# A sort whose addition of rank columns writes int32 itself, without a separate conversion

## The chip, the cores and the metric

The kernel runs on one core of a Trainium2 chip. The metric is the device time in microseconds of one execution. The core's engines are TensorE (matrix products; PE in the profile, PEld for its weight loads), VectorE (DVE), ScalarE (ACT), GpSimd (POOL) and SyncE (SP, which here only issues transfers). "DVEq" and the like are an engine's instruction queue, which handles waits and registers ahead of the engine.

## The reference

The program is one layer of a graph network followed by a mixture of experts, on 12500 nodes of 256 features, with 212500 weighted edges and 8 experts of which each node takes 2:

```python
edge_index = jnp.stack([src, dst])
x = x + gnn(layernorm(x), edge_index, edge_weight, W, b)      # gnn: out[src] += weight * (H @ W)[dst], plus b
x = x + ffn(layernorm(x))                                     # ffn: top 2 of 8 experts, gelu, weighted sum
```

## The kernel before

The sum over edges needs the edges of each tile of 125 nodes together. The kernel therefore begins with a sort: it puts every edge into the list of its tile (100 tiles). Then comes the stage that gathers, for each tile, the feature rows of its listed edges, sums them with one-hot products on TensorE, and runs router and experts behind that.

The sort takes the edges as 1661 columns of 128, in 32 rounds (ROUNDS) of 52 columns (RC). Rounds 0 to 24 also carry the feature work, one slab of 500 nodes each: normalize, transpose, multiply by W, store to `features`. Rounds 25 to 31 carry only the sort. Rounds 2 to 23 and 26 to 29 are written as two hardware loops of two rounds a turn; the others are written out.

One round on VectorE is the function `sort_round(k, s, first, last, feat)`. Each edge needs its rank among the edges of the same tile, so far in this round. TensorE makes counts of ranks in PSUM, packed four tiles to a number, six bits each (function `before` on TensorE). On VectorE then:

- line 757 multiplies the counts by the one-hot `eq4`, into `prod` (52 columns of 26 numbers);
- line 699 (`ranks_wanted`) prepares the next round's `eq4`;
- line 762 adds each group of 26 numbers of `prod`, which leaves one number per edge, in `word_f`, float32;
- line 705 (`ranks_weighted`) prepares `ohp` of the next round;
- line 766 converts `word_f` to whole numbers in `word_of`, int32;
- line 738 (`stats0`, four instructions, only with feature work) takes statistics of a slab;
- line 770 shifts `word_of` right by the edge's own `shift`, and line 778 masks six bits of it; lines 774 and 779 build the one-hot of the tile between them;
- line 783 copies the digits as bf16, line 744 (`means0`) aggregates statistics, line 787 compares with the slot numbers, and lines 793 and 795 multiply two record words into `M`.

When `M` is there, TensorE multiplies it with the tile's one-hot (`place`, line 1319), ScalarE copies the result out (`lists_out`, lines 1132 to 1138), and GpSimd appends it to the lists in memory with an indirect transfer (line 543), four times a round. With the last append done, SyncE loads the lists, VectorE decodes them (lines 880 to 886), and GpSimd begins its 1800 gathers of feature rows (line 590).

Each engine takes its instructions in order. Waits are semaphores: an instruction bumps one when it has ended (`then_inc`), and `wait_ge` holds the engine's queue until it has a value. `s_prod` says that the products are there, `s_word_f` that the sums are, `s_word` that the converted numbers are. Line 770 waits for `s_word`, in the round with feature work behind line 738 and in the others directly behind line 766. In the last round line 705 is left out, as there is no next round.

Buffers of the sort are cut one after another out of one region `U` by `carve`; `word_f` (52 words) lies ahead of `word_of`, the digits, `Wg`, two bf16 matrices, `counts` and the four `listed` buffers.

Of the kernel before, what the change touches and what calls it, by code (L numbers as in the profile page):

```python
# [6 lines left out]
f32 = mybir.dt.float32  # L7
bf16 = mybir.dt.bfloat16
i32 = mybir.dt.int32
ALU = mybir.AluOpType  # L10
ACT = mybir.ActivationFunctionType
AX = mybir.AxisListType
# [45 lines left out]
def carve(region, parts):  # L58

    at, views = 0, []  # L60
    for shape, dt in parts:
        words = ceil_div(int(mybir.dt.size(dt)) * _prod(shape), 4)
        v = region[:, at:at + words]
        if dt != f32:
            v = v.bitcast(dt)
        v = v[:, 0:_prod(shape)]
        if len(shape) == 2:
            v = v.rearrange("p (a b) -> p a b", a=shape[0])
        if len(shape) == 3:
            v = v.rearrange("p (a b c) -> p a b c", a=shape[0], b=shape[1])  # L70
        views.append(v)
        at += words
    assert at <= region.shape[1], (at, region.shape)
    return views


def gnn_moe(nc, x, src, dst, edge_weight, gnn_W, gnn_b, gamma, beta, Wr, br, W1, b1_cols, W2, b2, out):
# [19 lines left out]
    RC = BC * SUBS  # L97
# [15 lines left out]
    SL = 40  # L113
    MW = 2 * SL + 1
# [41 lines left out]
    with ctx:  # L156
# [6 lines left out]
        def sem2(name):  # L163
# [4 lines left out]
        sums = nc.dram_tensor("sums", [(NOBUCKET + 1) * P, D], f32, kind="Internal").ap()  # L168
# [21 lines left out]


        (xin_a, xin_b, xn0, xT0_a, xT0_b, hw_a, hw_b, src_raw, dst_raw, w_raw, word0, word1, spare, shift, hi, hi4, weight, iota_hi,
         iota_4, slot_no, eq4_a, eq4_b, ohp, prod, oh_a, oh_b, at_slot, M, word_f, word_of, digit_up, digit_of, slot_of,
         Wg, lower_bf, ones_bf, counts, *listed) = carve(U, [
            ((T0, D), f32), ((T0, D), f32), ((T0, D), f32), ((T0, R0), f32), ((T0, R0), f32), ((2, D), f32), ((2, D), f32),
            ((COLS + 1,), i32), ((COLS + 1,), i32), ((COLS + 1,), f32), ((EC,), i32), ((EC,), i32), ((EC,), i32),
            ((EC,), i32), ((EC, 2), bf16), ((EC, 2), bf16), ((EC, 2), bf16), ((TILES,), bf16), ((HB_,), bf16),
            ((RC, SL), bf16), ((RC, HB_), bf16), ((RC, HB_), bf16), ((RC, HB_), bf16), ((RC, HB_), f32), ((RC, TILES), bf16), ((RC, TILES), bf16),
            ((RC, SL), bf16), ((RC, MW), f32), ((RC,), f32), ((RC,), i32), ((RC,), i32), ((RC,), i32), ((RC, 2), bf16),
            ((KD, D), f32), ((P,), bf16), ((P,), bf16), ((ROUNDS * SUBS,), f32), *[((4 * SL,), bf16)] * 4])  # L200
        xin, xn0 = (xin_a[0:R0, :, :], xin_b[0:R0, :, :]), xn0[0:R0, :, :]
        xT0, hw_sb, oh = (xT0_a, xT0_b), (hw_a[0:R0, :, :], hw_b[0:R0, :, :]), (oh_a, oh_b)
# [5 lines left out]
        def in_pairs(z):  # L208
            return z.rearrange("p c (h f) -> p c h f", f=2)
# [46 lines left out]

        s_dve, s_pool = sem("s_dve"), sem("s_pool")

        (s_ready, s_digits, s_spread, s_eq4, s_ohp, s_before, s_prod, s_word_f, s_word, s_digit_up, s_digit, s_slot_of, s_oh, s_at, s_m1, s_m, s_main, s_lists,
         s_room) = map(sem, (  # L260
             "s_ready s_digits s_spread s_eq4 s_ohp s_before s_prod s_word_f s_word s_digit_up s_digit s_slot_of s_oh s_at s_m1 s_m s_main s_lists "
             "s_room").split())
        s_list_st = [sem(f"s_list_st{s}") for s in range(LB)]

# [389 lines left out]
        def _(dve):  # L654
            v = nc.vector
# [40 lines left out]
            def ranks_wanted(k, s):  # L696

                cols = bass.ds(k * RC, RC)
                v.tensor_tensor(in_pairs(eq4[s]), hi4[:, cols, None, :].broadcast_to([P, RC, HB_ // 2, 2]),
                                iota_42[:, None, :, :].broadcast_to([P, RC, HB_ // 2, 2]), ALU.is_equal).then_inc(s_eq4, 1)  # L700

            def ranks_weighted(k, s):
                cols = bass.ds(k * RC, RC)
                dve.wait_ge(s_eq4, k + 1)
                v.tensor_tensor(in_pairs(ohp), in_pairs(eq4[s]), weight[:, cols, None, :].broadcast_to([P, RC, HB_ // 2, 2]),  # L705
                                ALU.mult).then_inc(s_ohp, 1)
# [27 lines left out]
            def stats0(i, h):  # L734

                dve.wait_ge(s_xin[h], (i - h) * 8 + 16)
                for t in range(T0):
                    last = v.bn_stats(stt0[:, 6 * t:6 * t + 6], xin[h][:, t, :])  # L738
                last.then_inc(s_stat0, 1)

            def means0(i):
                hold(dve, s_stat0, i + 1)
                for t in range(T0):
                    last = v.bn_aggr(mv0[:, 2 * t:2 * t + 2], stt0[:, 6 * t:6 * t + 6])
                last.then_inc(s_var0, 1)

            def scales0(i):

                dve.wait_ge(s_std0, i + 1)
                step(v.reciprocal(rs0, rs0))  # L750
                v.scalar_tensor_tensor(nb0, mv0[:, 0:2 * T0:2], -1.0, rs0, ALU.mult, ALU.mult).then_inc(s_rs0, 1)

            def sort_round(k, s, first, last, feat):

                cols = bass.ds(k * RC, RC)
                dve.wait_ge(s_before, k * SUBS + SUBS)
                v.tensor_tensor(prod.rearrange("p (s c) b -> p s (c b)", s=BANKS), ps[:, 0:BANKS, 0:XW],  # L757
                                eq4[s].rearrange("p (s c) b -> p s (c b)", s=BANKS), ALU.mult).then_inc(s_prod, 1)
                if not last:
                    ranks_wanted(k + 1, 1 - s)  # L760
                dve.wait_ge(s_prod, k + 1)
                v.tensor_reduce(word_f, prod, AX.X, ALU.add).then_inc(s_word_f, 1)  # L762
                if not last:
                    ranks_weighted(k + 1, 1 - s)
                dve.wait_ge(s_word_f, k + 1)
                v.tensor_copy(word_of, word_f).then_inc(s_word, 1)
                if feat:
                    stats0(k, s)
                dve.wait_ge(s_word, k + 1)
                v.tensor_tensor(digit_up, word_of, shift[:, cols], ALU.arith_shift_right).then_inc(s_digit_up, 1)  # L770
                if not first:

                    dve.wait_ge(s_main, k * SUBS - SUBS)
                v.tensor_tensor(in_pairs(oh[s][:, 0:RC // 2, :]),
                                hi[:, bass.ds(k * RC, RC // 2), None, :].broadcast_to([P, RC // 2, TILES // 2, 2]),
                                iota_hi2[:, None, :, :].broadcast_to([P, RC // 2, TILES // 2, 2]), ALU.is_equal)
                dve.wait_ge(s_digit_up, k + 1)
                v.tensor_single_scalar(digit_of, digit_up, 63, ALU.bitwise_and).then_inc(s_digit, 1)
                v.tensor_tensor(in_pairs(oh[s][:, RC // 2:RC, :]),
                                hi[:, bass.ds(k * RC + RC // 2, RC // 2), None, :].broadcast_to([P, RC // 2, TILES // 2, 2]),  # L780
                                iota_hi2[:, None, :, :].broadcast_to([P, RC // 2, TILES // 2, 2]), ALU.is_equal).then_inc(s_oh, 1)
                dve.wait_ge(s_digit, k + 1)
                v.tensor_copy(slot_of, digit_of[:, :, None].broadcast_to([P, RC, 2])).then_inc(s_slot_of, 1)
                if feat:
                    means0(k)
                dve.wait_ge(s_slot_of, k + 1)
                v.tensor_tensor(in_pairs(at_slot), slot_no2, slot_of[:, :, None, :].broadcast_to([P, RC, SL // 2, 2]),  # L787
                                ALU.is_equal).then_inc(s_at, 1)
                dve.wait_ge(s_at, k + 1)
                if not first:  # L790

                    dve.wait_ge(s_main, k * SUBS)
                v.tensor_tensor(M[:, :, 0:SL], at_slot, words_f[0][:, cols, None].broadcast_to([P, RC, SL]),  # L793
                                ALU.mult).then_inc(s_m1, 1)
                v.tensor_tensor(M[:, :, SL:2 * SL], at_slot, words_f[1][:, cols, None].broadcast_to([P, RC, SL]),  # L795
                                ALU.mult).then_inc(s_m, 1)
                if feat:
                    scales0(k)

            assert ROUNDS0 % 2 == 1 and ROUNDS0 + 3 < ROUNDS and SUBS == 4  # L800
            FP = ROUNDS0 // 2
            sort_round(0, 0, True, False, True)
            dve.wait_ge(s_spread, 3)
            sort_round(1, 1, False, False, True)
            with dve.Fori(1, FP) as i:
                step.enter(i, 1, 2)
                sort_round(i * 2, 0, False, False, True)
                sort_round(i * 2 + 1, 1, False, False, True)
# [730 lines left out]
```

## Time and profile before

| | |
|---|---|
| median of 3 runs | 3354.65 us (3353.11 to 3359.55) |
| the profiled execution | 3354.13 us |
| its span, first to last instruction | 3352.2 us |
| mean granted TensorE clock | 0.885 of 2.4 GHz |
| busy: PE, DVE, ACT, POOL | 2514.0, 1712.9, 789.9, 2305.7 us |

The profile is of one execution. A record of an instruction has a start and a length; on VectorE the next record often starts before the one ahead has ended, so the distance from start to start says what an instruction costs in a series. "Idle before" is the time in which an engine had no instruction, with what released it. "Issue" as a releaser means that the engine waited for nothing that the profile shows.

### The profile page before, as it was taken

How to read it: one execution, taken by the hardware profiler on the slowest of the kernel's cores; microseconds unless marked ns; L12 is line 12 of the kernel's file. 1: busy time of each engine (PE TensorE's matmuls, PEld its weight loads, DVE VectorE, ACT ScalarE, POOL GpSimd, SP SyncE). 2: the span in 40 equal slices, each digit the busy share in tenths (PEclk: the TensorE clock that was granted, in tenths of full speed). 3: DMA queues.
4: the chain of work that ended last, by engine and by line, in shares of the span. 5: the costliest groups of instructions: out<-in, count | busy, mean ns of one | idle time of the engine just before them, and what ended most of it. 6: DMA issues, size and time to landing. Idle time of an engine off the chain costs nothing.

```text
span 3352.2 us, 43592 instructions
## 1 busy us (share of the span) xinstructions
PE 2514.0 (75%) x13522; PEld 2154.1 (64%) x13522; DVE 1712.9 (51%) x4604; ACT 789.9 (24%) x1743; POOL 2305.7 (69%) x2344
## 2 busy tenths in 40 slices
PE   5888873454459875798948898399884999599895
PEld 4777762343347764677737777377773877487774
DVE  9999993434334453344533445234452355434444
ACT  3444420000012121222212222022220222123331
POOL 2333345777777777777777777777777777776776
PEclk8999996776689887899978999699996999899998
DMA  4555613444345454555545555455554655455897
GB/s 133 172 181 169 197 30 101 143 143 142 110 138 163 142 150 130 145 156 165 156 132 157 151 157 164 125 161 160 157 155 124 174 162 161 141 164 164 268 280 237
DMA packets 357080, 524.58 MB, mean 156 GB/s; under 512 B 66893, under 2 KB 282789, under 8 KB 356901
## 3 DMA queue, kind: packets, MB, share of 16 engines
q0 software_dynamic: 109696, 292.63, 29.9%
q1 hardware_dynamic: 193927, 177.88, 17.1%
q10 hardware_dynamic: 53278, 51.87, 4.7%
q8 instruction: 89, 1.46, 0.2%
q14 instruction: 90, 0.74, 0.1%
HBM read 372.91 MB, written 149.24 MB: 156 GB/s over the span
## 4 chain that ended last, share of the span: by engine, by line
POOL 54%; issue 24%; DVE 10%; PE 8%; DMA 2%; SPq 1%; ACT 0%; ACTq 0%; DVEq 0%; POOLq 0%
POOL U L590 48%; POOL expert_in L601 5%; PE ps L1467 3%; PE ps L1454 3%; DVE U L795 2%; DMA U<-expert_in 1%; PE ps L1404 1%; DVE U L787 1%; DVE small L738 1%; DVE U L705 1%; DVE U L1062 1%; DVE U L757 0%; DVE U L793 0%; POOL U L629 0%; DVE U L762 0%
## 5 line engine op out<-in xcount | busy, mean ns | idle before, releaser
L590 POOL DMA_INDIRECT U<-features,U x1800 | 1731.4, 962 | 556.6 <-issue 547.7
L1404 PE MATMUL ps<-U 128*125 128x256 f32 x3600 | 923.3, 422 | 604.3 <-DMA U<-features,U 604.3
L1404 PEld LDWEIGHTS ps<-U 128*125 128x125 f32 x3600 | 756.7, 212 | 758.1 <-DMA U<-features,U 623.4
L1467 PE MATMUL ps<-U 128*128 x2384 | 546.6, 382 | 20.7 <-ACT U L1245 20.7
L1454 PE MATMUL ps<-U 128*128 128x256 f32 x2384 | 540.3, 380 | 16.1 <-DVE U L952 14.4
L1454 PEld LDWEIGHTS ps<-U 128*128 128x128 f32 x2384 | 451.8, 190 | 82.0 <-DVE U L952 21.1
L1467 PEld LDWEIGHTS ps<-U 128*128 128x128 f32 x2384 | 442.2, 190 | 88.7 <-issue 34.2
L899 DVE TENSOR_SCALAR U<-iota_row,U 128x125 f32<-128x125 f32 x1800 | 472.4, 364 | 22.8 <-PE ps L1404 22.4
L1245 ACT ACTIVATE U<-ps,U 128x256 f32<-128x256 f32 x596 | 245.0, 472 | 958.0 <-PE ps L1454 957.4
L543 POOL DMA_INDIRECT edge_lists<-U,list_at x128 | 174.7, 1365 | 342.6 <-issue 246.6
L952 DVE COPY U<-ps 128x512 f32<-128x512 f32 x149 | 102.9, 691 | 588.4 <-PE ps L1294 582.6
L960 DVE TENSOR_TENSOR U<-ps,U 128x512 f32<-128x512 f32 x149 | 102.9, 691 | 399.7 <-PE ps L1467 399.5
L601 POOL DMA_INDIRECT expert_in<-U,slot x200 | 198.7, 993 | 76.4 <-issue 60.6
L629 POOL DMA_INDIRECT U<-expert_out,back x200 | 192.9, 964 | 62.0 <-issue 59.7
L1319 PE MATMUL ps<-U 128*100 128x162 bf16 x1664 | 160.4, 256 | 86.2 <-DVE U L795 77.3
L1319 PEld LDWEIGHTS ps<-U 128*100 128x100 bf16 x1664 | 149.1, 142 | 100.7 <-issue 96.8
L1221 ACT ACTIVATE U<-ps 128x500 f32<-128x500 f32 x50 | 29.4, 588 | 590.2 <-PE ps L1294 590.2
L1294 PE MATMUL ps<-ident,U 128*128 128x128 f32 (+1 forms) x996 | 150.2, 280 | 18.7 <-DMA U<-expert_in 12.2
L1235 ACT ACTIVATE U<-U 128x1024 f32 x149 | 158.2, 1061 | 7.9 <-issue 7.3
L1294 PEld LDWEIGHTS ps<-ident,U 128*128 128x128 f32 (+1 forms) x996 | 119.6, 147 | 39.5 <-DMA U<-expert_in 17.7
L1309 PE MATMUL ps<-U 128*128 128x312 bf16 (+11 forms) x1536 | 139.9, 241 | 0.0
L944 DVE TENSOR_TENSOR logits<-ps,br_row 125x16 f32<-125x16 f32 x50 | 8.7, 175 | 250.8 <-PE ps L1424 250.7
(153 smaller groups left out, 1989.5 us busy)
## 6 DMA issues: line engine op xcount, KB each, us to landing
expert_in<-zeros SPq DMA_DIRECT2D x75, 512.0 KB
U<-expert_in SPq DMA_DIRECT2D x149, 256.0 KB, 3.9
expert_out<-U ACTq DMA_DIRECT2D x149, 256.0 KB, 3.3
U<-features,U POOLq DMA_INDIRECT x1800, 3.0
U<-in_b SPq DMA_DIRECT2D x149, 128.0 KB, 3.6
residual<-U SPq DMA_DIRECT2D x50, 256.0 KB, 3.7
U<-residual SPq DMA_DIRECT2D x50, 256.0 KB, 5.3
U<-in_x SPq DMA_DIRECT2D x25, 500.0 KB
```

The source lines that it names most:

```text
L543: q.indirect_dma_start(out=edge_lists, out_offset=bass.IndirectOffsetOnAxis(ap=list_at[b][0:TILES, 0:1], axis=0), in_=listed[b][0:TILES, : ...
L590: q.indirect_dma_start(out=gathered[:, s * CPT + c, :], out_offset=None, in_=features[:, :], in_offset=bass.IndirectOffsetOnAxis(ap=src_ro ...
L601: q.indirect_dma_start(out=expert_in[:, :], out_offset=bass.IndirectOffsetOnAxis(ap=slot[:, 2 * j + t, k:k + 1], axis=0), in_=tok_ring[:, ...
L629: q.indirect_dma_start(out=y_ring[r][:, 2 * t + k, :], out_offset=None, in_=expert_out[0:G0[part_of(j) + 1] * GT, :], in_offset=bass.Indir ...
L899: last = v.tensor_scalar(onehot_w[:, s * CPT + c, :], iota_row[:, 0:R], row_f[:, u:u + 1], edge_wf[:, u:u + 1], ALU.is_equal, ALU.mult)
L1235: a.activation(W1g.rearrange("p k h -> p (k h)"), W1_all[:, bass.ds(e * (KD * H), KD * H)], ACT.Copy).then_inc(s_w1, 1)
L1245: a.activation(hT[:, k, :], ps[:, HB + k // 2, GT * (k % 2):GT * (k % 2) + GT], ACT.Gelu, bias=b1_all[:, bass.ds(e * KH + k, 1)]).then_inc ...
L1294: return nc.tensor.transpose(out_, in_, ident[0:n, 0:n])
L1319: last = mm(ps[0:TILES, 4 + s % 2, 0:2 * MW], oh[par][:, s * BC + c, :], M_bf[:, s * BC + c, :], start=(c == 0), stop=(c == BC - 1))
L1404: last = mm(ps[0:R, AGG + s, 0:D], onehot_w[:, s * CPT + c, :], gathered[:, s * CPT + c, :], start=(c == 0), stop=(c == CPT - 1))
L1454: last = mm(ps[:, HB + k // 2, GT * (k % 2):GT * (k % 2) + GT], W1g[:, j, k * P:(k + 1) * P], xT[:, j, :], start=(j == 0), stop=(j == KD - 1))
L1467: last = mm(ps[:, YB, j * D:(j + 1) * D], hT[:, k, j * P:(j + 1) * P], W2_all[:, bass.ds(e * (KH * D) + k * D, D)], start=(k == 0), stop=( ...
```

## The change

The addition of line 762 gets `word_of` (int32) as its output and bumps `s_word` itself. The conversion of line 766, the wait in front of it, the semaphore `s_word_f` and the buffer `word_f` are removed. The buffers that lie behind `word_f` move forward by 52 words. Inputs, number of elements and order of all other instructions stay.

```diff
@@ -190,13 +190,13 @@
 
 
         (xin_a, xin_b, xn0, xT0_a, xT0_b, hw_a, hw_b, src_raw, dst_raw, w_raw, word0, word1, spare, shift, hi, hi4, weight, iota_hi,
-         iota_4, slot_no, eq4_a, eq4_b, ohp, prod, oh_a, oh_b, at_slot, M, word_f, word_of, digit_up, digit_of, slot_of,
+         iota_4, slot_no, eq4_a, eq4_b, ohp, prod, oh_a, oh_b, at_slot, M, word_of, digit_up, digit_of, slot_of,
          Wg, lower_bf, ones_bf, counts, *listed) = carve(U, [
             ((T0, D), f32), ((T0, D), f32), ((T0, D), f32), ((T0, R0), f32), ((T0, R0), f32), ((2, D), f32), ((2, D), f32),
             ((COLS + 1,), i32), ((COLS + 1,), i32), ((COLS + 1,), f32), ((EC,), i32), ((EC,), i32), ((EC,), i32),
             ((EC,), i32), ((EC, 2), bf16), ((EC, 2), bf16), ((EC, 2), bf16), ((TILES,), bf16), ((HB_,), bf16),
             ((RC, SL), bf16), ((RC, HB_), bf16), ((RC, HB_), bf16), ((RC, HB_), bf16), ((RC, HB_), f32), ((RC, TILES), bf16), ((RC, TILES), bf16),
-            ((RC, SL), bf16), ((RC, MW), f32), ((RC,), f32), ((RC,), i32), ((RC,), i32), ((RC,), i32), ((RC, 2), bf16),
+            ((RC, SL), bf16), ((RC, MW), f32), ((RC,), i32), ((RC,), i32), ((RC,), i32), ((RC, 2), bf16),
             ((KD, D), f32), ((P,), bf16), ((P,), bf16), ((ROUNDS * SUBS,), f32), *[((4 * SL,), bf16)] * 4])
         xin, xn0 = (xin_a[0:R0, :, :], xin_b[0:R0, :, :]), xn0[0:R0, :, :]
         xT0, hw_sb, oh = (xT0_a, xT0_b), (hw_a[0:R0, :, :], hw_b[0:R0, :, :]), (oh_a, oh_b)
@@ -256,9 +256,9 @@
 
         s_dve, s_pool = sem("s_dve"), sem("s_pool")
 
-        (s_ready, s_digits, s_spread, s_eq4, s_ohp, s_before, s_prod, s_word_f, s_word, s_digit_up, s_digit, s_slot_of, s_oh, s_at, s_m1, s_m, s_main, s_lists,
+        (s_ready, s_digits, s_spread, s_eq4, s_ohp, s_before, s_prod, s_word, s_digit_up, s_digit, s_slot_of, s_oh, s_at, s_m1, s_m, s_main, s_lists,
          s_room) = map(sem, (
-             "s_ready s_digits s_spread s_eq4 s_ohp s_before s_prod s_word_f s_word s_digit_up s_digit s_slot_of s_oh s_at s_m1 s_m s_main s_lists "
+             "s_ready s_digits s_spread s_eq4 s_ohp s_before s_prod s_word s_digit_up s_digit s_slot_of s_oh s_at s_m1 s_m s_main s_lists "
              "s_room").split())
         s_list_st = [sem(f"s_list_st{s}") for s in range(LB)]
 
@@ -759,11 +759,10 @@
                 if not last:
                     ranks_wanted(k + 1, 1 - s)
                 dve.wait_ge(s_prod, k + 1)
-                v.tensor_reduce(word_f, prod, AX.X, ALU.add).then_inc(s_word_f, 1)
+                with nc.allow_low_precision(reason="sums of whole numbers below 2 ** 24 are exact in float32 and in int32"):
+                    v.tensor_reduce(word_of, prod, AX.X, ALU.add).then_inc(s_word, 1)
                 if not last:
                     ranks_weighted(k + 1, 1 - s)
-                dve.wait_ge(s_word_f, k + 1)
-                v.tensor_copy(word_of, word_f).then_inc(s_word, 1)
                 if feat:
                     stats0(k, s)
                 dve.wait_ge(s_word, k + 1)
```

## Rows read from the trace of the kernel before

**Rows 1.** The page: VectorE's 40 slices, chain by engine, GpSimd's gathers

```profile
DVE  9999993434334453344533445234452355434444
...
POOL 54%; issue 24%; DVE 10%; PE 8%; DMA 2%; SPq 1%; ACT 0%; ACTq 0%; DVEq 0%; POOLq 0%
...
L590 POOL DMA_INDIRECT U<-features,U x1800 | 1731.4, 962 | 556.6 <-issue 547.7
```

**Rows 2.** Busy time by stretch: us, each engine (instructions), clock, DMA, GB/s

```profile
31.00:420.00 389.00, 325.76 (x3100) 288.89 (x3100) 382.35 (x574) 170.36 (x598) 130.30 (x95) 0.94 0.52 168
...
420.00:514.00 94.00, 68.95 (x724) 62.24 (x724) 92.19 (x89) 25.92 (x124) 39.07 (x29) 0.91 0.10 28
```

**Rows 3.** VectorE's waits to 525 us: us, times, longest

```profile
DVE U L757 <- issue: 2.4, 10, 0.3
```

**Rows 4.** Order in time near 326 us, TensorE and GpSimd: start, length, idle before

```profile
326.37 1.99 PE L1319 MATMUL ps<-U 128*100 128x162 bf16 x13 [2.82 <-DVE U L795]
...
330.16 1.65 POOL L543 DMA_INDIRECT edge_lists<-U,list_at  x1 [5.40 <-issue]
```

**Rows 5.** The chain that ended last, 514 to 536 us: start, length

```profile
514.48 2.25 DVE U L795
...
533.38 0.99 POOL U L590
```

**Rows 6.** GpSimd's waits over the whole span: us, times, longest

```profile
POOL U L590 <- issue: 547.7, 1798, 0.3
...
POOL U L590 <- PE ps L1404: 1.8, 1, 1.8
```

**Rows 7.** VectorE's groups to 620 us: busy us, mean ns, idle before

```profile
L762 DVE TENSOR_REDUCE U<-U 128x52 f32<-128x1352 f32 x32 | 49.8, 1555 | 0.0
...
L738 DVE BATCH_NORM_STATS2 small<-U 125x6 f32<-125x256 f32 x100 | 35.0, 413 | 0.0
...
L766 DVE CAST U<-U 128x52 int32<-128x52 f32 x32 | 5.9, 185 | 0.0
```

**Rows 8.** VectorE in order of time, a round with feature work

```profile
345.90 0.86 DVE L705 TENSOR_TENSOR U<-U 128x1352 bf16<-128x1352 bf16 x1
...
346.67 0.19 DVE L766 CAST U<-U 128x52 int32<-128x52 f32 x1
...
346.77 1.40 DVE L738 BATCH_NORM_STATS2 small<-U 125x6 f32<-125x256 f32 x4
...
348.08 0.20 DVE L770 TENSOR_TENSOR U<-U 128x52 int32<-128x52 int32 x1
...
348.19 1.51 DVE L774 TENSOR_TENSOR U<-U 128x2600 bf16<-128x2600 bf16 x1
```

**Rows 9.** VectorE in order of time, a loop round without feature work

```profile
438.28 0.19 DVE L766 CAST U<-U 128x52 int32<-128x52 f32 x1
...
438.64 0.22 DVE L770 TENSOR_TENSOR U<-U 128x52 int32<-128x52 int32 x1 [0.17 <-DVE U L766]
...
438.88 1.52 DVE L774 TENSOR_TENSOR U<-U 128x2600 bf16<-128x2600 bf16 x1
```

**Rows 10.** VectorE in order of time, the last round

```profile
505.67 1.56 DVE L762 TENSOR_REDUCE U<-U 128x52 f32<-128x1352 f32 x1
...
507.26 0.19 DVE L766 CAST U<-U 128x52 int32<-128x52 f32 x1
...
507.49 0.22 DVE L770 TENSOR_TENSOR U<-U 128x52 int32<-128x52 int32 x1
```

**Rows 11.** VectorE's groups to 620 us, casts and an int32 line

```profile
L722 DVE SCALAR_TENSOR_TENSOR U<-U 128x1661 int32<-128x1661 int32 x1 | 1.9, 1889 | 0.0
...
L679 DVE CAST U<-U 128x208 bf16<-128x208 int32 x1 | 0.4, 448 | 0.1
...
L688 DVE CAST U<-U 128x208 bf16<-128x208 int32 x1 | 0.3, 270 | 0.1
...
L685 DVE CAST U<-U 128x208 bf16<-128x208 f32 x1 | 0.3, 269 | 0.1
```

## The prediction

> **What bounds the kernel now.** I read the page first, then busy time by stretch, then VectorE's groups and order in the sort, then the waits and the chain that ended last. The page's chain line [rows 1] puts most of the time on GpSimd, so the sort is not the long part of this kernel; but VectorE is busy nine tenths or more in the first six of 40 slices, which is where the sort lies. The stretches say the same with numbers: of the 389.0 us between 31 and 420 VectorE works 382.35, of the next 94.0 it works 92.19, while TensorE and GpSimd have room [rows 2]. VectorE's own waits in the sort are small: the longest that recurs is 2.4 us over ten rounds, at the loop's back edge [rows 3]. Each other engine waits for VectorE: in a round near 326 us TensorE had been idle for 2.82 us when the records of that round became ready, and GpSimd for 5.40 us before its first append [rows 4]. So whatever a round of the sort loses on VectorE, the sort loses, up to that room.
>
> What follows the sort is a chain in series. VectorE's last multiplication at 514.48 leads through TensorE, ScalarE and four appends to the first row gather of GpSimd at 533.38 [rows 5], some 19 us in which nothing else is being waited for. From there GpSimd issues 1800 gathers whose mean is 962 ns [rows 1] with about 0.30 us between two (547.7 us over 1798), and it waits for TensorE once, for 1.8 us [rows 6]. That stage runs at GpSimd's own pace from whenever it begins. A microsecond saved in the sort should therefore be a microsecond at the end.
>
> **The change, part by part.**
>
> *The conversion goes.* Line 766 runs 32 times, 185 ns each, 5.9 us in sum [rows 7]. That sum is not its price, because VectorE starts an instruction before the record of the one ahead has ended. What counts is the time from its start to the start of its successor.
>
> In the 25 rounds with feature work its successor is the first of the statistics of line 738, which doesn't need the result. There line 766 starts at 346.67 and line 738 at 346.77 [rows 8]: 0.10 us. Over the 25 rounds these differences are 0.09 or 0.10 and sum to 2.40 us. Without the instruction, line 738 should follow line 705 at the distance that line 766 has now, 0.77 us (345.90 to 346.67). So 2.40 us go here.
>
> In the 7 rounds without feature work its successor is line 770, which needs its result and waits for it. In a round of the loop line 766 starts at 438.28 and line 770 at 438.64 [rows 9], 0.36 us; the four loop rounds give 0.36, 0.33, 0.36 and 0.33. In the three rounds outside the loop it is 0.23, 0.21 and 0.23, the last from 507.26 to 507.49 [rows 10]. Sum 2.05 us. After the change line 770 waits for the addition itself. In six of the seven rounds line 705 lies between the two and covers that wait (0.77 us from start to start). In the last round nothing does, and line 770 should start where line 766 starts now, 1.59 us behind the addition [rows 10]. So the whole 2.05 us go.
>
> There is a second part to the four loop rounds. Behind such a late line 770, line 774 follows 0.24 or 0.22 us later (438.64 to 438.88 [rows 9]) where in the feature rounds it follows after 0.11 (348.08 to 348.19 [rows 8]). I read the extra as the engine's queue still preparing line 774 because it had stood at the wait. With line 770 released early, line 705 covers that too: 0.12 + 0.10 + 0.12 + 0.10, about 0.45 us. Its bounds are nothing and 0.45; I take 0.45, because line 738's cover in the feature rounds removes it there.
>
> The Trainium skill bears on this, in VectorE: DVE Perf Modes, section "The DRAIN you can't avoid". By its measured chain of copies, with and without a semaphore after each, a wait costs nothing extra. These rows differ: the same line 766 holds 0.10 us with no wait behind it and 0.21 to 0.36 us with one [rows 8 to 10]. By that rule the seven rounds would give only 7 x 0.10 and the sum would be about 3.1 us.
>
> *The addition writes int32 in place of float32.* It takes 1555 ns for 1352 elements [rows 7], 1.15 ns for each. No reduction with an int32 result is in this trace, so its price is bounded. From below: the conversion at the output is free. For this speaks that the same cast to bf16 costs 270 ns from int32 and 269 from float32, and that an int32 line of 1661 elements takes 1889 ns, 1.14 ns for each, no slower than float32 [rows 11]. From above: a third cast of the same size, line 679, took 448 ns, 0.18 us more than the other two; that on each of 32 additions is 5.7 us. I take nothing, since three of the four rows show no price on the type and line 679 ran once, while constants were still being made elsewhere.
>
> *The rest.* The semaphore and wait between addition and conversion go; the wait sat in VectorE's queue behind line 705 and nothing behind it was late, so I price it at nothing beyond the above. In the loops its cover is line 705's 0.77 us. The buffer of 52 words goes, which moves later buffers by 208 bytes; no queue is passed and no transfer changes its size, so I take nothing.
>
> **Sum.** 2.40 + 2.05 + 0.45 = 4.90 us. Against the room of 2.82 us on TensorE per round, at most 0.5 us per round is taken, so no other engine comes into play. The profiled execution took 3354.13 us, 1.93 more than its span; less 4.90 that is 3349.2. From the median of the three runs, 3354.65, it is 3349.75. I forecast 3349.5, which is 0.15% below the median.
>
> **Rivals.**
>
> *The wait stays.* If VectorE still pauses at line 770 in the seven rounds, now for the addition, only the slot of 0.10 us comes free in each round: 32 x 0.10 = about 3.1 us, 3351.3. Against it: the addition has ended before line 705 has, except in the last round. The skill's rule on semaphores, weighed above, comes to the same time by another way.
>
> *The conversion is worth its whole record.* Line 705's record runs 0.85 us, and line 766 starts before it ends. Should that overlap come back to line 738 in full, the feature rounds give up to 25 x 0.185 = 4.6, with 2.5 for the others 7.1 us: 3347.3. Against it stand 25 differences of 0.09 to 0.10.
>
> *The int32 result makes the addition slower.* This is the case on the other side. The place is line 762, in series on VectorE in all 32 rounds. It decides from 4.90 / 32 = 0.153 us each, an addition of 1.71 us. A streaming line with a dearer element is the statistics of line 738, 413 ns for 256 [rows 7], 1.61 ns each; at that rate the addition would take 2.18 us, 32 x 0.63 = 20 us more, and the kernel 3369.6. Against it: that line's figure carries a fixed part, and the int32 line of 1661 elements goes at 1.14 ns.
>
> *The gain is hidden.* If another engine set the sort's pace or the gathers did not begin earlier, the time stays at 3354.6. TensorE's and GpSimd's idle time [rows 4] and the series of [rows 5] speak against it.
>
> *The later part shifts by itself.* The three runs differ by 6.4 us with no change, from 3353.11 to 3359.55; another phase between the gathers and the loads can move the end by 2 or 3 us either way, an estimate from half that spread, so the forecast's 3349.5 to between 3346.5 and 3352.5.
>
> **Chances.** Forecast 0.58; wait stays 0.10; whole record 0.06; slower addition 0.08, of which half lies between the forecast and 3355 (0.18 us each) and half beyond; hidden 0.06; later part shifts 0.12. 0.2% of the median is 6.7 us, about what a measurement of this kernel tells from no change: faster means below 3347.9, slower above 3361.4. Faster collects most of the whole-record case, a part of the shifts and of the scatter about the forecast: 0.17. Slower collects the dear half of the slower addition and a little scatter: 0.06. Same: 0.77. The range goes from the whole-record case less the 1.5 us by which the lowest run lies under the median, 3345.5, to the hidden case with as much scatter above it, 3356.
>
> **What would show it.** In the profile after, line 766's cast is gone; the addition keeps 1.55 us at 1352 elements; line 738 starts 0.77 us after line 705; line 770 starts 0.77 us after line 705 in the rounds without features, and line 774 about 0.12 us later; a pair of feature rounds takes 0.19 us less (31.3 now), a late loop round about 0.45 less than its 14.1. The first gather starts near 528.5 and not 533.4, and the end moves by as much. It is wrong if the addition grows beyond 1.6 us, if line 738 or 770 starts later than said, or if the first gather comes earlier and the end doesn't.

## The result and the profile after

The changed kernel takes 3351.86 us (median of 22 runs, 3347.12 to 3356.21), the kernel before 3355.91 in 22 runs taken with them. The ratio is 0.9986, with a 95% interval from 0.998 to 0.9992: 4.7 us less, between 2.7 and 6.7. The forecast was 4.90 us less, 0.15%. The gain is clear of zero and lies inside the 0.2% that was set as the bound of "same". The forecast time, 3349.5 us, was worked out from the median of three runs, 3354.65; the 22 runs of the kernel before lie 1.26 higher, which is about half of the 2.4 us between forecast and measured time.

The page after, in the lines that answer to [rows 1]: VectorE is as full as before in the sort, and the chain is still GpSimd's.

```profile
DVE  9999993443334453344533445244451446334444
...
POOL 54%; issue 24%; DVE 10%; PE 7%; DMA 2%; SPq 1%; ACT 0%; DVEq 0%; ACTq 0%; POOLq 0%
...
L590 POOL DMA_INDIRECT U<-features,U x1800 | 1731.8, 962 | 556.5 <-issue 547.7
```

VectorE's groups up to 620 us (busy us, mean ns of one, idle before) answer to [rows 7]. The addition, now line 763, keeps its 1555 ns with an int32 result, and no line 766 is left.

```profile
L763 DVE TENSOR_REDUCE U<-U 128x52 int32<-128x1352 f32 x32 | 49.8, 1555 | 0.0
...
L738 DVE BATCH_NORM_STATS2 small<-U 125x6 f32<-125x256 f32 x100 | 35.0, 413 | 0.0
```

A round with feature work in order of time (start, length), which answers to [rows 8]. The statistics start 0.77 us behind line 705, where the conversion started before; line 773 (formerly 774) follows the shift, now line 769, after 0.11.

```profile
343.95 0.86 DVE L705 TENSOR_TENSOR U<-U 128x1352 bf16<-128x1352 bf16 x1
344.72 1.40 DVE L738 BATCH_NORM_STATS2 small<-U 125x6 f32<-125x256 f32 x4
346.04 0.20 DVE L769 TENSOR_TENSOR U<-U 128x52 int32<-128x52 int32 x1
346.15 1.51 DVE L773 TENSOR_TENSOR U<-U 128x2600 bf16<-128x2600 bf16 x1
```

A loop round without feature work, which answers to [rows 9]. The shift starts 0.77 us behind line 705 and has no idle time ahead of it; line 773 follows after 0.13, not 0.24.

```profile
434.85 0.85 DVE L705 TENSOR_TENSOR U<-U 128x1352 bf16<-128x1352 bf16 x1
...
435.62 0.21 DVE L769 TENSOR_TENSOR U<-U 128x52 int32<-128x52 int32 x1
...
435.75 1.51 DVE L773 TENSOR_TENSOR U<-U 128x2600 bf16<-128x2600 bf16 x1
```

The last round, which answers to [rows 10]: with nothing between addition and shift, the shift waits, and starts 1.60 us behind the addition, as the conversion did.

```profile
501.00 1.56 DVE L763 TENSOR_REDUCE U<-U 128x52 int32<-128x1352 f32 x1
502.60 0.21 DVE L769 TENSOR_TENSOR U<-U 128x52 int32<-128x52 int32 x1
```

The chain that ended last, at the end of the sort, answers to [rows 5]. Both rows are some 5 us earlier than before (514.48 and 533.38).

```profile
509.51 2.25 DVE U L794
...
528.30 0.99 POOL U L590
```

From the start of the first product of line 757 (29.22 us before, 29.09 after) to the start of the last multiplication (514.40 and 509.43 in the order of time) the sort took 485.18 us and takes 480.34: 4.84 less. The first gather comes 5.08 us earlier, and the span is 3348.4 us in place of 3352.2, 3.8 less. So 1.3 us of this execution's gain do not arrive at its end. The stretch from the first gather to the end of the span took 2818.8 us before and 2820.1 after. The experiments below say what to think of that.

### The profile page after: what moved, and what is told of

Read it like the earlier page. It is cut to its first block, busy times and chain, and to the rows that moved or that the text cites. A ratio compares the mean times of both kernels' runs of the same rounds, so it can differ in the third digit from the quotient of the medians.

```text
span 3348.4 us, 43560 instructions
## 1 busy us (share of the span) xinstructions
PE 2514.6 (75%) x13522; PEld 2154.8 (64%) x13522; DVE 1709.8 (51%) x4572; ACT 790.1 (24%) x1743; POOL 2315.8 (69%) x2344
## 4 chain that ended last, share of the span: by engine, by line
POOL 54%; issue 24%; DVE 10%; PE 7%; DMA 2%; SPq 1%; ACT 0%; DVEq 0%; ACTq 0%; POOLq 0%
POOL U L590 49%; POOL expert_in L601 5%; PE ps L1466 3%; DVE U L794 2%; PE ps L1453 2%; DMA U<-expert_in 2%; PE ps L1403 1%; DVE U L786 1%; DVE small L738 1%; DVE U L1061 1%; POOL U L629 1%; DVE U L757 0%; DVE U L792 0%; DVE U L763 0%; SPq L421 0%
## 5 line engine op out<-in xcount | busy, mean ns | idle before, releaser
L590 POOL DMA_INDIRECT U<-features,U x1800 | 1731.8, 962 | 556.5 <-issue 547.7
L543 POOL DMA_INDIRECT edge_lists<-U,list_at x128 | 185.9, 1452 | 326.6 <-issue 204.5
```

The lines of the kernel that those rows point to most:

```text
L543: q.indirect_dma_start(out=edge_lists, out_offset=bass.IndirectOffsetOnAxis(ap=list_at[b][0:TILES, 0:1], axis=0), in_=listed[b][0:TILES, : ...
L590: q.indirect_dma_start(out=gathered[:, s * CPT + c, :], out_offset=None, in_=features[:, :], in_offset=bass.IndirectOffsetOnAxis(ap=src_ro ...
```

## The experiments

The theory under test is that of the prediction: what an instruction costs on VectorE is the distance to the next start, a wait just behind it has a price of its own, an int32 result has none, and the sort is in series with the rest. The rivals: the type or the moved buffers have a share, the whole record of 185 ns counts, a wait costs nothing, or the gain is hidden from the end.

For each run the table gives the sort by the trace (from the first product of line 757 to the start of the last multiplication into `M`), the time of the first gather, the rest from there to the end of the span, and the ratio to the kernel before, whose runs were taken beside it. "Us by ratio" is that ratio less one, times the median of before with it (3355.91 for the changed kernel, 3359.38 for the next four, 3357.62 for the last two); "us by sort" is the sort less 485.18.

| kernel | sort | first gather | rest | ratio (95%) | us by ratio | us by sort |
|---|---|---|---|---|---|---|
| before | 485.18 | 533.38 | 2818.8 | 1 | | |
| changed | 480.34 | 528.30 | 2820.1 | 0.9986 (0.998 to 0.9992) | -4.7 | -4.84 |
| int32 sum, copy kept | 485.09 | 532.25 | 2824.7 | 1.0002 (0.9992 to 1.0011) | +0.7 | -0.09 |
| layout kept | 480.13 | 527.69 | 2823.5 | 0.9986 (0.9976 to 0.9995) | -4.7 | -5.05 |
| eight casts more | 505.92 | 553.34 | 2822.2 | 1.0059 (1.0043 to 1.0076) | +19.8 | +20.74 |
| wait exposed | 493.66 | 541.10 | 2824.1 | 1.0028 (1.0018 to 1.0037) | +9.4 | +8.48 |
| no cast to pairs | 476.27 | 523.68 | 2824.2 | 0.9969 (0.9958 to 0.998) | -10.4 | -8.91 |
| the same, aggregates moved | 470.61 | 518.02 | 2820.8 | 0.995 (0.9939 to 0.9962) | -16.8 | -14.57 |

**The type of the result, alone.** The kernel before, with an int32 sum; the copy behind it and its wait stay.

```diff
-            ((RC, SL), bf16), ((RC, MW), f32), ((RC,), f32), ((RC,), i32), ...
+            ((RC, SL), bf16), ((RC, MW), f32), ((RC,), i32), ((RC,), i32), ...
...
-                v.tensor_reduce(word_f, prod, AX.X, ALU.add).then_inc(s_word_f, 1)
+                with nc.allow_low_precision(reason="whole numbers below 2 ** 24"):
+                    v.tensor_reduce(word_f, prod, AX.X, ALU.add).then_inc(s_word_f, 1)
```

> The addition writes int32, and a copy from int32 to int32 stays where the conversion was, with its wait. If the gain is the slot of the removed instruction and the wait behind it, and the type of the addition's result has no price, VectorE's order in time is that of the kernel before: first gather near 533.4 us (within 0.3), time that of before. If the int32 result itself costs or gives something, the addition leaves 1555 ns and the first gather moves by 32 times the difference.

The groups of this kernel:

```profile
L763 DVE TENSOR_REDUCE U<-U 128x52 int32<-128x1352 f32 x32 | 49.7, 1553 | 0.0
...
L767 DVE COPY U<-U 128x52 int32<-128x52 int32 x32 | 5.8, 182 | 0.0
```

The addition takes 1553 ns, and the sort 485.09 us, 0.09 from the kernel before. The type has no price and gives no gain. The first gather lies 1.1 us ahead of what was expected, more than the 0.3 allowed; the sort's part is in place, and the difference is in the chain from the last multiplication to the first gather, 18.06 us here and 18.98 before. That chain has transfers in it and took 18.06 to 18.98 us in the eight traces, so the sort's own length is the better measure.

The same loop round as in [rows 9], with the copy in place of the conversion, shows the wait unchanged (438.15 to 438.50, then 0.25):

```profile
438.15 0.18 DVE L767 COPY U<-U 128x52 int32<-128x52 int32 x1
438.50 0.21 DVE L771 TENSOR_TENSOR U<-U 128x52 int32<-128x52 int32 x1 [0.17 <-DVE U L767]
...
438.75 1.51 DVE L775 TENSOR_TENSOR U<-U 128x2600 bf16<-128x2600 bf16 x1
```

**The moved buffers, alone.** The changed kernel with an unused buffer of 52 words where `word_f` was.

```diff
-         iota_4, slot_no, eq4_a, eq4_b, ohp, prod, oh_a, oh_b, at_slot, M, word_of, digit_up, digit_of, slot_of,
+         iota_4, slot_no, eq4_a, eq4_b, ohp, prod, oh_a, oh_b, at_slot, M, unused, word_of, digit_up, digit_of, slot_of,
...
-            ((RC, SL), bf16), ((RC, MW), f32), ((RC,), i32), ((RC,), i32), ...
+            ((RC, SL), bf16), ((RC, MW), f32), ((RC,), f32), ((RC,), i32), ((RC,), i32), ...
```

> The changed kernel with the 52 words left in place, so that no buffer moves. If the move of the buffers plays no part: first gather near 528.3 us, time that of the changed kernel, about 4 to 5 us under the kernel before. If the 208 bytes matter, either the first gather or the 2811 us from it to the last record moves by more than 2 us.

The sort takes 480.13 us and the ratio is the changed kernel's, with intervals that leave room for some 3 us. The rest is 3.4 us longer than the changed kernel's 2820.1, beyond the 2 us that were named (the 2811 us of the expectation run to GpSimd's last record, the 2818.8 of the table to the end of the span). But the kernel before and the one with the copy kept, whose buffers lie alike, have 2818.8 and 2824.7. So the rest varies as much without a move of the buffers, and the time shows nothing of the 208 bytes.

**Eight more casts.** The changed kernel, with eight conversions in each round that write to a buffer nobody reads.

```diff
...
+                for n in range(8):
+                    v.tensor_copy(cast_to[:, n, :], w_raw[:, 0:RC])
                 if feat:
                     stats0(k, s)
                 dve.wait_ge(s_word, k + 1)
```

> The changed kernel with eight more conversions of 52 numbers in each round of the sort, which nothing waits for. Start-to-start price of 0.095 us: 256 x 0.095 = 24.3 us, first gather near 552.6, and if the sort is in series with the rest, the end as much later, some 20 us over the kernel before (3375). Price of the whole record of 0.185 us: 47 us, first gather near 575.7 and 43 us over before. If the gain in the sort is hidden from the end, the first gather moves and the time doesn't.

VectorE in order of time, one round (the eight casts are one merged row):

```profile
343.72 0.85 DVE L705 TENSOR_TENSOR U<-U 128x1352 bf16<-128x1352 bf16 x1
344.49 0.96 DVE L767 CAST U<-U 128x52 int32<-128x52 f32 x8
345.26 1.40 DVE L738 BATCH_NORM_STATS2 small<-U 125x6 f32<-125x256 f32 x4
```

Eight casts hold 0.77 us from start to start, 0.096 each, though their records have a mean of 202 ns:

```profile
L757 DVE TENSOR_TENSOR U<-ps,U 128x1352 f32<-128x1352 f32 x32 | 50.1, 1564 | 3.6 <-issue 3.5
...
L767 DVE CAST U<-U 128x52 int32<-128x52 f32 x256 | 29.8, 202 | 0.0
```

The sort grew by 25.58 us over the changed kernel's, against 24.3 expected; the casts hold 24.83 us of it, line 757's idle time at the loop's back edge 1.1, as it is 3.5 us in place of 2.4, and the other distances are 0.3 us shorter in sum. Against the kernel before, the time is 19.8 us longer by the ratio (14.4 to 25.5) and the sort 20.74. The whole record, 47 us, is out, and so is a sort that is hidden from the end.

**A wait exposed.** The kernel before, with the conversion behind the statistics, right ahead of the shift that needs it.

```diff
-                dve.wait_ge(s_word_f, k + 1)
-                v.tensor_copy(word_of, word_f).then_inc(s_word, 1)
                 if feat:
                     stats0(k, s)
+                dve.wait_ge(s_word_f, k + 1)
+                v.tensor_copy(word_of, word_f).then_inc(s_word, 1)
                 dve.wait_ge(s_word, k + 1)
```

> The kernel before with the conversion put behind the statistics, directly ahead of the shift that waits for it, in the 25 rounds with feature work too. If the wait behind a conversion is dear, as in the seven other rounds: 22 loop rounds by (0.35 - 0.095 + 0.12) and 3 others by 0.145 us are 8.7 us, first gather near 542.1, time about 0.26% over before. If a wait costs nothing, the order is only exchanged: first gather 533.4, time that of before.

VectorE in order of time, one feature round of the loop:

```profile
353.63 1.40 DVE L738 BATCH_NORM_STATS2 small<-U 125x6 f32<-125x256 f32 x4
354.95 0.18 DVE L768 CAST U<-U 128x52 int32<-128x52 f32 x1
355.29 0.21 DVE L770 TENSOR_TENSOR U<-U 128x52 int32<-128x52 int32 x1 [0.17 <-DVE U L768]
355.54 1.51 DVE L774 TENSOR_TENSOR U<-U 128x2600 bf16<-128x2600 bf16 x1
```

The same instructions, one pair exchanged: the distance behind the conversion is now 0.34 us in place of 0.10, and the one behind the shift 0.25 in place of 0.11. The sort grew by 8.48 us against 8.7 expected, and the time by 0.28% (0.18 to 0.37). The wait of the shift is the price, not the conversion.

**The next conversion, and a kernel that beats both.** First the same kind of edit at line 783: the mask reads the low half of each number as int16 and writes the pairs that the comparison needs into `slot_of`, now int16, and the cast to bf16 goes.

```diff
-                v.tensor_single_scalar(digit_of, digit_up, 63, ALU.bitwise_and).then_inc(s_digit, 1)
+                v.tensor_single_scalar(slot_of, digit_up.bitcast(i16).rearrange("p (c f) -> p c f", f=2)[:, :, 0:1]
+                                       .broadcast_to([P, RC, 2]), 63, ALU.bitwise_and).then_inc(s_slot_of, 1)
...
-                dve.wait_ge(s_digit, k + 1)
-                v.tensor_copy(slot_of, digit_of[:, :, None].broadcast_to([P, RC, 2])).then_inc(s_slot_of, 1)
```

> The changed kernel, and the same kind of edit at the next conversion: the mask of the digits writes the pairs itself, as int16, and the cast to bf16 is gone. By start-to-start distances: 25 x 0.12 in the feature rounds and 7 x 0.24 in the others (its wait goes too), 4.7 us less than the changed kernel: first gather near 523.6, time about 9.5 us under the kernel before. If the comparison of bf16 with int16 is slower than its 1218 ns, or the mask with a 16-bit input slower than 186, the gain goes: from 0.15 us per round it is nothing.

VectorE in order of time, one feature round; the aggregates of line 745 (formerly 744) follow line 779 at its own pace, and line 791 still waits 0.15 us for the comparison:

```profile
345.61 0.21 DVE L778 TENSOR_SCALAR U<-U 128x104 int16<-128x104 int16 x1
345.73 1.51 DVE L779 TENSOR_TENSOR U<-U 128x2600 bf16<-128x2600 bf16 x1
347.15 0.37 DVE L745 BATCH_NORM_AGGREGATE small<-small 125x2 f32<-125x6 f32 x4
347.44 1.21 DVE L785 TENSOR_TENSOR U<-U 128x2080 bf16<-128x2080 bf16 x1
348.80 2.33 DVE L791 TENSOR_TENSOR U<-U 128x2080 f32<-128x2080 bf16 x1 [0.15 <-DVE U L785]
```

The sort is 4.07 us shorter than the changed kernel's, against 4.7 expected: the wider mask holds 0.12 us where it held 0.10 (0.8 us less in 32 rounds). Then the aggregates go behind the comparison, to cover that last wait:

```diff
-                if feat:
-                    means0(k)
                 dve.wait_ge(s_slot_of, k + 1)
                 v.tensor_tensor(in_pairs(at_slot), slot_no2, ..., ALU.is_equal).then_inc(s_at, 1)
+                if feat:
+                    means0(k)
                 dve.wait_ge(s_at, k + 1)
```

> As the run without the cast to pairs, and the four aggregates of the statistics put behind the comparison, where the multiplication waits for it (1.36 us from start to start, where 1.21 is the comparison's own pace). If waits are what is left to cover: 22 x 0.27 + 3 x 0.16 + 7 x 0.24 = 8.1 us less than the changed kernel, first gather near 520.2, time about 12 to 13 us under the kernel before (0.38%). If a wait costs nothing, the move gives nothing and the first gather is that of the run without the cast to pairs.

```profile
341.22 1.51 DVE L779 TENSOR_TENSOR U<-U 128x2600 bf16<-128x2600 bf16 x1
342.64 1.24 DVE L783 TENSOR_TENSOR U<-U 128x2080 bf16<-128x2080 bf16 x1
343.79 0.37 DVE L745 BATCH_NORM_AGGREGATE small<-small 125x2 f32<-125x6 f32 x4
344.08 2.29 DVE L791 TENSOR_TENSOR U<-U 128x2080 f32<-128x2080 bf16 x1
```

In this feature round of the same kind, from line 779 to the first multiplication it is 2.86 us, where it is 3.07 in the run above (345.73 to 348.80). The sort is 9.73 us shorter than the changed kernel's, against 8.1 expected; the comparison's own pace was 1.15 us and not the 1.21 taken for it. Two further terms, which that expectation left out, nearly cancel: the wider mask costs 0.75 us, and the feature rounds take 0.88 us less from the first multiplication to the second. The ratio to the kernel before is 0.995, 0.9939 to 0.9962, which is faster than both: the changed kernel's interval begins at 0.998.

## Why the prediction was right

*2.40 us in the feature rounds.* The 25 distances from line 705 to line 738 sum to 19.26 us, 0.77 each as the prediction had it. The slot of the conversion is gone and nothing took its place. That a slot is 0.096 us and not a record's 185 or 202 ns is shown by the eight casts.

*2.05 us in the seven others.* The shift stands 0.77 us behind line 705 in six rounds and 1.60 behind the addition in the last, against 0.77 and 1.59 foreseen. The rival in which the wait stays is out. That the wait had been dear, and not the conversion, is shown by the exposed wait.

*0.45 us behind the shift in the loops.* The distance fell from 0.24 and 0.22 us to 0.12 and 0.13 in these four rounds, 0.42 in sum. The exposed wait brings 0.22 to 0.25 back in the feature rounds of the loop. The cause named for it, the queue's preparation of line 774, is an inference from where it occurs; no run took it apart.

*Nothing for the type, nothing for the layout.* Both are shown by runs of their own, the first in the trace to 2 ns per addition, the second to 0.2 us in the sort and some 3 us in the time.

*4.90 in sum.* The sort lost 4.84, of which 2.30 in the 25 rounds with feature work and 2.54 in the seven others. The forecast of 31.3 us less 0.19 for a pair of feature rounds fits too: from 324.52 to 355.66 it is 31.14. The four late loop rounds took 14.09 to 14.15 us and take 13.66 to 13.74, 0.41 to 0.49 less.

*One to one to the end.* Over the seven kernels of the table, whose sorts lie -14.57 to +20.74 us from that of before, the times by ratio follow the sort, each within its interval. What one execution adds to that is scatter: the rest of the program, from the first gather on, took 2818.8 to 2824.7 us in the eight traces, in no order with the sort's length. The 1.3 us that did not arrive in the profiled execution are a fifth of that spread, so the traces give no reason to speak of a gain that is given back. Most of that spread lies in the gathers: their 1800 records sum to 1731.3 to 1735.7 us in the eight traces, 1731.4 and 1731.8 in the two with the shortest rest, 1735.7 in the one with the longest, the kernel with the copy kept:

```profile
L590 POOL DMA_INDIRECT U<-features,U x1800 | 1735.7, 964 | 555.9 <-issue 548.0
```

The kernel before itself had medians of 3355.91, 3359.38 and 3357.62 us on the three occasions on which it was run. Why the gathers differ is left open.

The Trainium skill, in VectorE: DVE Perf Modes, section "The DRAIN you can't avoid", has it that a semaphore after each of a chain of copies costs nothing extra. The measurement decides against it for instructions as short as these, 0.2 us long: by that rule the change would have given some 3.1 us and the exposed wait nothing, where the sort lost 4.84 us by the first and grew by 8.48 us by the second.

## What to carry to other kernels

Price an instruction that is to be removed by the distance from its start to its successor's start, in each kind of round apart: here 0.10 us where the successor was independent, 0.21 to 0.36 us and some more behind it where the successor waited. Order matters as much as count: an exchange of two instructions cost 8.5 us, nearly twice what removing one gave. A gain of 0.15% is read off the trace's own stretch to some 0.2 us (480.34 and 480.13 in the two kernels that differ in the layout alone), while the time of single executions scatters by more than the gain.

## What was not expected of the hardware

A bitwise mask on 16-bit halves, with its input repeated by a broadcast, took 207 ns for 104 outputs where the int32 mask took 185 for 52, and a comparison of bf16 with int16 kept its pace (1216 ns against 1218). From the conversion to the shift that waits for it, both some 0.2 us long, it was 0.31 to 0.38 us from start to start in the loops and 0.20 to 0.23 in rounds that are written out. This is not so behind every short instruction. In the kernel before, in the rounds without feature work, line 787 waits for line 783 and starts 0.24 or 0.25 us behind it, in the loops and outside; line 793 then follows line 787 after 1.38 to 1.40 us in the loops and 1.27 or 1.28 outside. A loop round and the last round:

```profile
441.84 0.20 DVE L783 CAST U<-U 128x104 bf16<-128x104 int32 x1
442.08 1.24 DVE L787 TENSOR_TENSOR U<-U 128x2080 bf16<-128x2080 bf16 x1
443.47 2.33 DVE L793 TENSOR_TENSOR U<-U 128x2080 f32<-128x2080 bf16 x1
...
510.56 0.21 DVE L783 CAST U<-U 128x104 bf16<-128x104 int32 x1
510.80 1.24 DVE L787 TENSOR_TENSOR U<-U 128x2080 bf16<-128x2080 bf16 x1
512.08 2.40 DVE L793 TENSOR_TENSOR U<-U 128x2080 f32<-128x2080 bf16 x1
```

Lines 770 and 793, which start later in the loops, read columns that the round's number picks (`cols`); line 787 does not. That this address is what costs 0.1 us more behind a wait in a loop is an inference from these rows, and no run took it apart.
